# Shared expert of a mixture-of-experts layer computed for 512 tokens at a time, its results added by VectorE, and the last row one-hots made by GpSimd

## The chip, the cores and the metric

The kernel runs on one core of a Trainium2 chip. A core has five engines with their own instruction queues: TensorE (PE: matmuls; PEld are its weight loads), VectorE (DVE), ScalarE (ACT), GpSimd (POOL) and SyncE (SP, which here only issues transfers). The metric is the device time of one execution in microseconds (us); of each kernel several executions are timed and the median is given.

## The reference

Two transformer layers over x (4 batches of 512 tokens, 256 wide). The stretch that the change touches is the end of the first layer's attention and the first half of its feed-forward layer:

```
x = x + attention(...)                             # per batch of 512 tokens
h = layernorm(x)                                   # "hn"; transposed: "hT"
shared = (silu(h @ ws_gate) * (h @ ws_up)) @ ws_down     # 256 -> 128 -> 256, for every token
scores = sigmoid(h @ gate_w.T)                     # 16 experts
topk_w, topk_idx = top_k(scores, 2);  topk_w = topk_w / sum * 2.5
routed = sum over the two chosen experts e of  topk_w * (silu(h @ w_gate[e]) * (h @ w_up[e])) @ w_down[e]
x = x + routed + shared
```

After it come a second attention (on a context of 1024 tokens) and a second mixture of experts, which the change leaves alone.

## The kernel before

All is in float32 except small tables. The order of work on each engine is written out by hand; semaphores join the engines. Tokens are in 16 tiles of 128 (four per batch). PSUM has eight banks of 512 float32 columns. Six (`ring_psum`), and after `ring.grow()` all eight (also `acc_psum`), are given out in turn by `ring.take(pe, key)`; `ring.wait_done(eng, key)` waits until PE has filled the bank of that key, `ring.evacuated(key)` is the semaphore that says that it was read out, and a later `take` of the same bank waits for that.

**Attention, batches 0 to 3.** Per batch PE makes projections, scores and weighted sums; its last steps are the denominators, the output projection `out_projection(b)` (L650, 8 matmuls of 256 columns), which waits for `attnT` (two halves in the last batch, DVE L1796), and DVE's `add_attention(b)` (L1811), which adds it to `x`. Then DVE's `normalize(("h", b))` makes `hn` (L1694 to L1715), PE transposes it (`expert_norm_transposes`, L659), ACT copies it out as `hT` (L1302), PE's `router` (L668) forms the scores, ACT takes the exponential (L1367), DVE's `choose` (L1820 to L1844) picks two experts per token, PE's `ranks` (L677 to L682) counts the earlier tokens of each expert, and DVE's `place_choices` (L1857 to L1870) turns this into a row and a tile for each choice. For batches 0 to 2 all this lies under the attention of the next batch; for batch 3 there is no next batch.

**From there to the first expert slot.** DVE computes the experts' tiles (L1943 to L1951), then `rowhot` (a 128-wide one-hot in float16 for each tile and choice) and `tilehot` (L1933, L1939). The row one-hots of batches 0 to 2 are made by POOL (`row_onehots`, L1170) and those of batch 3 by DVE (L1955, 8 instructions). PE's `slot_sources` (L772) multiplies the two sets and so gets the list `source`: which token row stands in which row of the 47 slots of 128. DVE copies it out (L1965) and says `slots_ready` (L1968); POOL then gathers the rows with indirect transfers (L1194), and PE, ACT and DVE run the slots (`slot_turn` L786, `slot_up` L794, `slot_mid_turn` L801, `slot_down` L806), while SP stores results and loads the next stage's data.

**The shared expert** is worked on in 18 steps of one tile each (`shared_step(i)`, on PE and ACT): `shared_up` (L688: 2 matmuls of 256 columns, tokens on the partitions, gate and up side by side), ACT copies the up half (L1375) and takes the SiLU of the gate half (L1376), POOL multiplies them to `mid` (L1184), PE transposes `mid` (`shared_turn`, L695), ACT copies it out to `midT` (L1306), PE multiplies by the down weights (`shared_down`, L700), ACT copies that out to `ysb` (L1306), and POOL adds it to `x` (`add_shared`, L452). PE places steps 0 and 1 ahead of the last output projection, 2 to 5 behind it, and 6 to 17 behind the router of batch 3; the ranks come after step 9. A float32 matmul is two passes of the array in the trace, so it counts as two there.

## Time and profile before

| what | value |
|---|---|
| median of 3 runs | 961.08 us (959.7 to 966.11) |
| the profiled execution's own time | 963.05 us, its span 961.3 us |
| busy in the span | PE 84%, DVE 72%, ACT 47%, POOL 33% |
| mean granted TensorE clock | 0.92 of full speed |
| stretch of the shared expert | 368.9 to 412.6 us, with gaps |
| the slots | 422 to 508 us |

Times in the rows below are microseconds from the span's start. A row of a timeline merges neighbouring instructions of one line (x8: eight of them) and ends, in square brackets, with the engine's idle time before it and what ended it. "PEclk" is the clock that TensorE was granted: 1.00 is 2.4 GHz, 0.50 is 1.2 GHz.

### The profile page before, as it was taken

The numbers are of one execution on the slowest core, as the hardware profiler recorded it, in microseconds if no ns is written. First come the engines' busy times: TensorE is split into PE (matmuls) and PEld (weight loads), VectorE is DVE, ScalarE is ACT, GpSimd is POOL, SyncE is SP. The second block draws the span as 40 slices with busy tenths as digits, with TensorE's granted clock in tenths as the row PEclk, the third lists the DMA queues.
The fourth block names the chain that finished last, engine by engine and source line by source line (L and its number), as shares of the span: only waits on it lengthen the run. The fifth ranks groups of instructions, "written<-read, shape, count | busy, mean of one in ns | idle before, by whom it ended". The sixth has DMA issues, their size and how long they took to land.

```text
span 961.3 us, 13213 instructions
## 1 busy us (share of the span) xinstructions
PE 804.2 (84%) x4146; PEld 558.6 (58%) x4146; DVE 688.2 (72%) x1879; ACT 453.4 (47%) x903; POOL 314.9 (33%) x343
## 2 busy tenths in 40 slices
PE   4999999899989998859994798899965507999990
PEld 2654674376447545747782476566744406888870
DVE  5779778878886777555554835759688977777765
ACT  2377367546733672513331346272622306776750
POOL 2000010110010003465544581424241554676740
PEclk9999999999999999779996989999988557999995
DMA  7000001000000000719984510000000502665618
GB/s 260 23 1 23 23 1 43 3 23 23 1 1 1 23 2 0 285 51 288 287 213 146 183 50 1 0 23 1 23 0 1 217 5 63 205 211 180 240 52 273
DMA packets 47795, 82.89 MB, mean 86 GB/s; under 512 B 5648, under 2 KB 36368, under 8 KB 47472
## 3 DMA queue, kind: packets, MB, share of 16 engines
q1 hardware_dynamic: 39664, 60.15, 18.4%
q0 software_dynamic: 7632, 20.85, 7.4%
q10 hardware_dynamic: 432, 1.05, 0.3%
q8 instruction: 35, 0.57, 0.2%
q14 instruction: 32, 0.26, 0.1%
HBM read 60.14 MB, written 21.89 MB: 85 GB/s over the span
## 4 chain that ended last, share of the span: by engine, by line
PE 58%; DVE 22%; ACT 9%; issue 5%; POOL 3%; DMA 3%; SPq 0%; DVEq 0%; ACTq 0%; POOLq 0%
PE acc_psum L619 8%; PE ring_psum L607 6%; PE ring_psum L575 5%; PE ring_psum L560 4%; PE ring_psum L994 3%; PE ring_psum L794 2%; PE ring_psum L856 2%; PE ring_psum L587 2%; PE ring_psum L1016 2%; PE ring_psum L875 2%; PE ring_psum L806 2%; PE acc_psum L794 2%; PE ring_psum L650 2%; ACT h_parts L1647 2%; ACT h L1645 1%
## 5 line engine op out<-in xcount | busy, mean ns | idle before, releaser
L1779 DVE TENSOR_TENSOR psums<-psums,probs 128x1024 f32<-128x1024 f32 x80 | 98.0, 1224 | 17.8 <-ACT probs L1354 10.7
L1354 ACT ACTIVATE probs<-ring_psum,mbias,rkey 128x512 f32<-128x512 f32 x128 | 89.7, 779 | 31.8 <-issue 11.4
L619 PE MATMUL acc_psum<-probs,vals 128*64 128x512 f32 x384 | 96.3, 610 | 2.4 <-ACT probs L1354 2.4
L1170 POOL TENSOR_SCALAR rowhot<-iota,rrow 128x128 f16<-128x128 f32 x24 | 13.9, 600 | 173.7 <-DVE rtile L1870 173.7
L1266 POOL DMA_INDIRECT y_choices<-y,y_to x40 | 42.2, 1056 | 47.1 <-DVE y L2336 37.9
L1194 POOL DMA_INDIRECT xg<-h_rows,source x47 | 44.6, 950 | 37.9 <-PE ring_psum L786 33.9
L619 PEld LDWEIGHTS acc_psum<-probs,vals 128*64 128x64 f32 x384 | 24.0, 136 | 48.5 <-issue 42.0
L1354 ACT ACTIVATE probs<-ring_psum,lbias,rkey 128x512 f32<-128x512 f32 x64 | 44.5, 782 | 15.9 <-PE ring_psum L607 13.0
L1253 POOL DMA_INDIRECT xg<-l_rows,source x40 | 46.6, 1166 | 15.0 <-issue 9.4
L994 PE MATMUL ring_psum<-eT_parts,w_parts 128*128 128x320 f32 x288 | 48.3, 322 | 3.6 <-issue 2.2
L856 PE MATMUL ring_psum<-ctx_t,uT 128*128 128x512 f32 x100 | 48.5, 623 | 2.8 <-ACT uT L1447 1.6
L994 PEld LDWEIGHTS ring_psum<-eT_parts,w_parts 128*128 128x128 f32 x288 | 44.6, 197 | 7.6 <-issue 5.9
L560 PE MATMUL ring_psum<-xnT,wkv 128*128 128x512 f32 x96 | 47.4, 640 | 1.0 <-ACT xnT L1284 1.0
L1162 POOL TENSOR_TENSOR qs<-qn,rq 128x1024 f32<-128x1024 f32 x4 | 7.6, 1902 | 119.8 <-DVE rq L1676 119.8
L2324 DVE TENSOR_TENSOR h_parts<-h,h_parts 128x320 fp32r<-128x320 f32 x64 | 31.5, 492 | 20.1 <-ACT h_parts L1647 20.1
L875 PE MATMUL ring_psum<-ctx_n,cprobT 128*128 128x256 f32 x192 | 45.0, 389 | 0.8 <-ACT cprobT L1302 0.8
L607 PE MATMUL ring_psum<-qhi,khi 64*128 64x512 f32 x192 | 43.3, 446 | 2.3 <-ACT probs L1354 2.3
L575 PE MATMUL ring_psum<-wkv,xnT 128*128 128x256 f32 x192 | 43.4, 379 | 0.0
L575 PEld LDWEIGHTS ring_psum<-wkv,xnT 128*128 128x128 f32 x192 | 36.5, 190 | 8.4 <-issue 3.8
L1205 POOL DMA_INDIRECT yg<-y_rows,slot_u x32 | 30.4, 951 | 29.3 <-DMA y_rows<-ysb 13.2
L875 PEld LDWEIGHTS ring_psum<-ctx_n,cprobT 128*128 128x128 f32 x192 | 36.7, 196 | 5.8 <-ACT cprobT L1302 1.0
L607 PEld LDWEIGHTS ring_psum<-qhi,khi 64*128 64x128 f32 x192 | 18.2, 183 | 35.4 <-issue 28.8
(401 smaller groups left out, 2057.2 us busy)
## 6 DMA issues: line engine op xcount, KB each, us to landing
w<-in_w SPq DMA_DIRECT2D x32, 512.0 KB, 6.6
y_rows<-ysb SPq DMA_DIRECT2D x47, 128.0 KB, 4.2
ctx_in<-in_ctx SPq DMA_DIRECT2D x8, 512.0 KB, 3.9
e_gu<-in_e_gu SPq DMA_DIRECT2D x1, 4096.0 KB, 13.9
ctx_t<-in_ctxT SPq DMA_DIRECT2D x8, 512.0 KB, 5.7
ctx_n<-in_ctx SPq DMA_DIRECT2D x8, 512.0 KB, 5.5
y_choices<-zeros SPq DMA_DIRECT2D x1, 4096.0 KB, 15.6
y_both<-y_choices SPq DMA_DIRECT2D x16, 256.0 KB, 6.2
```

What stands on the lines that cost most here:

```text
L560: last = pe.matmul(bank, wkv[:, k, p * P:(p + 1) * P], xnT[:, g % 2, k, :], start=(k == 0), stop=(k == KC - 1))
L575: last = pe.matmul(bank[:, t * D:(t + 1) * D], xnT[:, g % 2, k, (2 * i + t) * P:(2 * i + t + 1) * P], w[:, k, :], start=(k == 0), stop=(k ...
L607: last = pe.matmul(ring.bank(("s", b, p, j, h)), keys[head, p, j * P:(j + 1) * P], queries[head, p, :], start=(n == 0), stop=(n == 2))
L619: last = pe.matmul(acc_psum[h * DH0:(h + 1) * DH0, m % 2, :], vals[:, j, (2 * p + h) * DH0:(2 * p + h + 1) * DH0], probs[:, n % NPROB, h, ...
L856: last = pe.matmul(bank, uT[:, k, s * P:(s + 1) * P], ctx_t[:, k, s, half * 512:(half + 1) * 512], start=(k == 0), stop=(k == KC - 1))
L875: last = pe.matmul(bank[:, 0:D], cprobT[:, n % 2, t * P:(t + 1) * P], ctx_n[:, n % B, t, :], start=(t == 0), stop=(t == CTB - 1))
L994: last = pe.matmul(bank[:, 0:CAP1], w1_parts[:, e % 2, wp, k * F1 + f * P:k * F1 + (f + 1) * P], eT_parts[:, e % 2, ep, k, :], start=(n == ...
L1194: pool.indirect_dma_start(xg[:, s % NXG, :], None, h_rows, bass.IndirectOffsetOnAxis(ap=source[:, s:s + 1], axis=0)).then_inc(gathered[s % ...
L1253: pool.indirect_dma_start(xg2[:, q % NXG1, :], None, l_rows, bass.IndirectOffsetOnAxis(ap=source[:, s:s + 1], axis=0)).then_inc(gathered2[ ...
L1266: pool.indirect_dma_start(y_choices, bass.IndirectOffsetOnAxis(ap=y_to[:, j:j + 1], axis=0), y2[:, j % 3, :], None).then_inc(y2_scattered[ ...
L1354: act.activation(probs[:, n % NPROB, h, :], ring.bank(key), ACT.Exp, bias=lbias[:, :] if j < TB else mbias[:, b, j - TB:j - TB + 1], scale ...
L1779: dve.tensor_tensor(dst, dst, src, ALU.add).then_inc(psums_added, 1)
```

## The change

The shared expert is worked on in four steps of 512 tokens. `shared_up(b)` forms gate and up with the 128 inner units on the partitions and 512 tokens in the columns (two banks, 4 matmuls of 512 columns); ACT takes the SiLU of the gate bank in one instruction; DVE multiplies it with the up bank, straight from PSUM, into `sh_mid`. Since the inner units already lie on the partitions, no transposition is needed: `shared_down(b)` takes slices of `sh_mid` as weights (4 matmuls of 256 columns into two banks), and DVE adds each bank to `x`, straight from PSUM. So PE's transposes, ACT's copies and all of POOL's work on the shared expert are gone. POOL makes the row one-hots of batch 3 too. The new order of the steps is in the diff; two definitions of semaphores, and a wait of ACT for them, are left out of it. Line numbers below the first hunk shift by up to 36.

```diff
@@ -295,12 +295,16 @@
         xg = place(at, "xg", [P, NXG, D])
+        shared_at = at[0]
         xgT = place(at, "xgT", [P, 3, D])
         silu = place(at, "silu", [P, 2, M0])
-        up = place(at, "up", [P, 2, M0])
         mid = place(at, "mid", [P, 2, M0])
         ysb = place(at, "ysb", [P, 3, D])
+        at = [shared_at]
+        sh_silu = place(at, "sh_silu", [P, 2, S])
+        sh_mid = place(at, "sh_mid", [P, 2, S])
@@ -446,17 +448,12 @@
-        def add_shared(pool, t):
-            ring.wait_evacuated(pool, ("sy", t))
-            pool.tensor_tensor(x[:, t, :], x[:, t, :], ysb[:, t % 2, :], ALU.add).then_inc(shared_added, 1)
         def combine(eng, link, n):
             eng.wait_ge(y_gathered[n % NYG], 32 * (n // NYG + 1))
-            if n == 0:
-                eng.wait_ge(shared_added, NT)
+            if n in (0, COMBINED_DVE):
+                ring.wait_evacuated(eng, ("sy", B - 1, 1))
             both = yg[:, n % NYG, :, :]
@@ -682,31 +679,24 @@
-            def shared_up(t):
-                bank = ring.take(pe, ("sgu", t))
-                for k in range(KC):
-                    last = pe.matmul(bank[:, 0:2 * M0], hT[:, k, t * P:(t + 1) * P], sh_gu[:, k, :],
-                                     start=(k == 0), stop=(k == KC - 1))
-                last.then_inc(unit_done, 1)
-            def shared_turn(t):
-                pe.wait_ge(shared_mid, t + 1)
-                bank = ring.take(pe, ("smT", t))
-                pe.transpose(bank[:, 0:P], mid[:, t % 2, :], ident[:, :]).then_inc(unit_done, 1)
-            def shared_down(t):
-                ring.wait_evacuated(pe, ("smT", t))
-                bank = ring.take(pe, ("sy", t))
-                pe.matmul(bank[:, 0:D], midT[:, t % 2, :], sh_dn[:, :], start=True, stop=True).then_inc(unit_done, 1)
-            def shared_step(i):
-                if i < NT:
-                    shared_up(i)
-                if 1 <= i <= NT:
-                    shared_turn(i - 1)
-                if i >= 2:
-                    shared_down(i - 2)
+            def shared_up(b):
+                for part, name in enumerate(("sg", "su")):
+                    bank = ring.take(pe, (name, b))
+                    for k in range(KC):
+                        last = pe.matmul(bank, sh_gu[:, k, part * M0:(part + 1) * M0], hT[:, k, b * S:(b + 1) * S],
+                                         start=(k == 0), stop=(k == KC - 1))
+                    last.then_inc(unit_done, 1)
+            def shared_down(b):
+                ring.wait_evacuated(pe, ("su", b))
+                for i in range(2):
+                    bank = ring.take(pe, ("sy", b, i))
+                    for t in range(2):
+                        last = pe.matmul(bank[:, t * D:(t + 1) * D], sh_mid[:, b % 2, (2 * i + t) * P:(2 * i + t + 1) * P], sh_dn[:, :],
+                                         start=True, stop=True)
+                    last.then_inc(unit_done, 1)
@@ -748,21 +738,18 @@
                 else:
-                    shared_step(0)
-                    shared_step(1)
+                    shared_up(0)
                 out_projection(b)
             ring.grow()
-            for i in range(2, 6):
-                shared_step(i)
+            shared_down(0)
+            shared_up(1)
             expert_norm_transposes(B - 1)
+            shared_down(1)
             router(B - 1)
-            for i in range(6, NT + 2):
-                shared_step(i)
-                if i == 9:
-                    ranks(B - 1)
+            shared_up(2)
+            ranks(B - 1)
+            shared_down(2)
+            shared_up(3)
@@ -776,6 +763,7 @@
             slot_sources(("source", 0), NSLOT0)
+            shared_down(3)
@@ -1177,15 +1165,7 @@
                     row_onehots(b - 1)
-            for t in range(NT):
-                ring.wait_evacuated(pool, ("sgu", t))
-                if t >= 2:
-                    ring.wait_done(pool, ("smT", t - 2))
-                pool.tensor_tensor(mid[:, t % 2, :], silu[:, t % 2, :], up[:, t % 2, :], ALU.mult).then_inc(shared_mid, 1)
-                if t >= 2:
-                    add_shared(pool, t - 2)
-            for t in (NT - 2, NT - 1):
-                add_shared(pool, t)
+            row_onehots(B - 1)
             pool.wait_ge(slots_ready, 1)
@@ -1366,24 +1346,12 @@
-            def shared_step(i):
-                if i < NT:
-                    key = ("sgu", i)
-                    ring.wait_done(act, key)
-                    if i >= 2:
-                        act.wait_ge(shared_mid, i - 1)
-                    act.activation(up[:, i % 2, :], ring.bank(key)[:, M0:2 * M0], ACT.Copy)
-                    act.activation(silu[:, i % 2, :], ring.bank(key)[:, 0:M0], ACT.Silu).then_inc(ring.evacuated(key), 1)
-                if 1 <= i <= NT:
-                    t = i - 1
-                    if t >= 2:
-                        ring.wait_done(act, ("sy", t - 2))
-                    copies_part(("smT", t), midT[:, t % 2, :], P)
-                if i >= 2:
-                    t = i - 2
-                    if t >= 2:
-                        act.wait_ge(shared_added, t - 1)
-                    copies_part(("sy", t), ysb[:, t % 2, :], D)
+            def shared_silu(b):
+                if b >= 2:
+                    ring.wait_evacuated(act, ("su", b - 2))
+                ring.wait_done(act, ("sg", b))
+                act.activation(sh_silu[:, b % 2, :], ring.bank(("sg", b)), ACT.Silu).then_inc(ring.evacuated(("sg", b)), 1)
@@ -1415,13 +1383,12 @@
                     keys(g + 3)
-            for i in range(6):
-                shared_step(i)
+            shared_silu(0)
+            shared_silu(1)
             expert_norm_turned(B - 1)
             router_exp(B - 1)
-            for i in range(6, NT + 2):
-                shared_step(i)
+            shared_silu(2)
+            shared_silu(3)
             for i in range(NSLOT0 + 3):
@@ -1869,6 +1834,23 @@
+            def shared_multiply(b):
+                ring.wait_evacuated(dve, ("sg", b))
+                ring.wait_done(dve, ("su", b))
+                if b >= 2:
+                    ring.wait_done(dve, ("sy", b - 2, 1))
+                dve.tensor_tensor(sh_mid[:, b % 2, :], sh_silu[:, b % 2, :], ring.bank(("su", b)),
+                                  ALU.mult).then_inc(ring.evacuated(("su", b)), 1)
+            def add_shared(b):
+                for i in range(2):
+                    key = ("sy", b, i)
+                    ring.wait_done(dve, key)
+                    xs = x[:, TB * b + 2 * i:TB * b + 2 * i + 2, :].rearrange("p t d -> p (t d)")
+                    dve.tensor_tensor(xs, ring.bank(key), xs, ALU.add).then_inc(ring.evacuated(key), 1)
             normalize(0)
@@ -1923,9 +1905,15 @@
                     key_low(g + 3)
+                else:
+                    shared_multiply(0)
                 add_attention(b)
             normalize(("h", B - 1))
+            shared_multiply(1)
+            add_shared(0)
+            add_shared(1)
             choose(B - 1)
+            shared_multiply(2)
             place_choices(B - 1)
@@ -1950,10 +1938,6 @@
             link(ins)
-            for t in range(TB * (B - 1), NT):
-                for k in range(2):
-                    last = dve.tensor_scalar(rowhot[:, t, k, :], iota[:, :], rrow[:, t, k:k + 1], None, ALU.is_equal)
-            last.then_inc(rowhot_ready, 1)
             link(dve.tensor_copy(rtile16[:, :, :], rtile[:, :, :]))
@@ -1966,6 +1950,9 @@
             dve.tensor_copy(eslot[:, 0:1], eslot_i[:, 0:1]).then_inc(slots_ready, 1)
+            shared_multiply(3)
+            add_shared(2)
+            add_shared(3)
```

The three places of the order on which most rests (engine, operation, output<-inputs; the waits of a row in brackets). First **PE, from the last batch's denominators on**; `sh_gu` are the shared expert's gate and up weights, `sh_dn` its down weights, `wout` the output projection's. Before:

```order
L688 MATMUL ring_psum<-sh_gu,hT 128x256 [waits evacuated1]
L688 MATMUL ring_psum<-sh_gu,hT 128x256
L695 MATMUL ring_psum<-ident,mid 128x128 [waits evacuated2,shared_mid]
L650 MATMUL ring_psum<-wout,attnT 128x256 [waits attn_evacuated,evacuated3]
L650 MATMUL ring_psum<-wout,attnT 128x256 x3
L650 MATMUL ring_psum<-wout,attnT 128x256 [waits attn_evacuated,evacuated4]
L650 MATMUL ring_psum<-wout,attnT 128x256 x3
L688 MATMUL ring_psum<-sh_gu,hT 128x256 [waits evacuated5]
L688 MATMUL ring_psum<-sh_gu,hT 128x256
```

And with the change:

```order
L687 MATMUL ring_psum<-hT,sh_gu 128x512 [waits evacuated0]
L687 MATMUL ring_psum<-hT,sh_gu 128x512
L687 MATMUL ring_psum<-hT,sh_gu 128x512 [waits evacuated1]
L687 MATMUL ring_psum<-hT,sh_gu 128x512
L647 MATMUL ring_psum<-wout,attnT 128x256 [waits attn_evacuated,evacuated2]
L647 MATMUL ring_psum<-wout,attnT 128x256 x3
L647 MATMUL ring_psum<-wout,attnT 128x256 [waits attn_evacuated,evacuated3]
L647 MATMUL ring_psum<-wout,attnT 128x256 x3
L697 MATMUL ring_psum<-sh_dn,sh_mid 128x256 [waits evacuated4,evacuated1]
L697 MATMUL ring_psum<-sh_dn,sh_mid 128x256
L697 MATMUL ring_psum<-sh_dn,sh_mid 128x256 [waits evacuated5]
L697 MATMUL ring_psum<-sh_dn,sh_mid 128x256
L687 MATMUL acc_psum<-hT,sh_gu 128x512 x4
```

The output projection no longer stands behind a matmul that waits for `shared_mid`, which POOL sets; four matmuls of 512 columns stand before it instead of four of 256 and a transpose, and a `shared_down` and a `shared_up` follow it.

Then **PE, around the router of batch 3** (`gate_w` is the router, `chosen` the ranks' input). Before, with most of the four steps 6 to 9 left out:

```order
L659 MATMUL ring_psum<-ident,hn 128x128 [waits evacuated2]
L659 MATMUL ring_psum<-ident,hn 128x128 x3
L668 MATMUL ring_psum<-gate_w,hT 128x16 [waits evacuated3,evacuated2,evacuated1]
L668 MATMUL ring_psum<-gate_w,hT 128x16 x7
L688 MATMUL ring_psum<-sh_gu,hT 128x256 [waits evacuated4]
L688 MATMUL ring_psum<-sh_gu,hT 128x256
L695 MATMUL ring_psum<-ident,mid 128x128 [waits evacuated5,shared_mid]
...
L700 MATMUL acc_psum<-sh_dn,midT 128x256 [waits evacuated7,evacuated3]
L677 MATMUL ring_psum<-chosen,before 128x64 [waits evacuated0,picks_ready]
L679 MATMUL ring_psum<-earlier,ones 128x64
L682 MATMUL ring_psum<-earlier,ones 128x16
```

And with the change:

```order
L656 MATMUL ring_psum<-ident,hn 128x128 x3
L697 MATMUL ring_psum<-sh_dn,sh_mid 128x256 [waits evacuated2,evacuated7]
L697 MATMUL ring_psum<-sh_dn,sh_mid 128x256
L697 MATMUL ring_psum<-sh_dn,sh_mid 128x256 [waits evacuated3]
L697 MATMUL ring_psum<-sh_dn,sh_mid 128x256
L665 MATMUL ring_psum<-gate_w,hT 128x16 [waits evacuated4,evacuated1,evacuated0]
L665 MATMUL ring_psum<-gate_w,hT 128x16 x7
L687 MATMUL ring_psum<-hT,sh_gu 128x512 [waits evacuated5]
L687 MATMUL ring_psum<-hT,sh_gu 128x512
L687 MATMUL acc_psum<-hT,sh_gu 128x512 [waits evacuated6]
L687 MATMUL acc_psum<-hT,sh_gu 128x512
L674 MATMUL acc_psum<-chosen,before 128x64 [waits evacuated7,picks_ready]
```

The first four rows, a `shared_down`, now stand between the transposes of `hn` and the router; behind the router one `shared_up`, and then the ranks, where four whole steps stood.

Last, **DVE, around the row one-hots of batch 3**. Before:

```order
L1950 TENSOR_TENSOR rtile<-rtile,dest_f 128x32 [waits dve_step]
L1951 TENSOR_SCALAR dest_f<-rtile 128x32 [waits dve_step]
L1955 TENSOR_SCALAR rowhot<-iota,rrow 128x128 [waits dve_step]
L1955 TENSOR_SCALAR rowhot<-iota,rrow 128x128 x7
L1957 CAST rtile<-rtile 128x32
L1933 TENSOR_TENSOR tilehot<-iota,rtile 128x32x47 [waits dve_step]
```

And with the change:

```order
L1938 TENSOR_TENSOR rtile<-rtile,dest_f 128x32 [waits dve_step]
L1939 TENSOR_SCALAR dest_f<-rtile 128x32 [waits dve_step]
L1941 CAST rtile<-rtile 128x32 [waits dve_step]
L1921 TENSOR_TENSOR tilehot<-iota,rtile 128x32x47 [waits dve_step]
L1927 TENSOR_TENSOR tilehot<-tilehot,token 128x32x47 [waits dve_step]
```

The eight row one-hots are gone from DVE; on POOL they now follow the eight of batch 2 as `row_onehots(B - 1)`, which waits for the last row of `place_choices`.

## Rows read from the trace of the kernel before

**Rows 1.** the page, the chain that ended last: its shares by engine.

```profile
PE 58%; DVE 22%; ACT 9%; issue 5%; POOL 3%; DMA 3%; SPq 0%; DVEq 0%; ACTq 0%; POOLq 0%
```

**Rows 2.** timeline of PE: start, us, engine, line, operation, count, [idle before].

```profile
368.91 1.99 PE L688 MATMUL ring_psum<-sh_gu,hT 128*128 128x256 f32 x8
373.61 0.33 PE L695 MATMUL ring_psum<-ident,mid 128*128 128x128 f32 x1 [2.70 <-POOL mid L1184]
373.77 5.31 PE L650 MATMUL ring_psum<-wout,attnT 128*128 128x256 f32 x16
...
387.48 1.78 PE L659 MATMUL ring_psum<-ident,hn 128*128 128x128 f32 x8 [2.77 <-DVE hn L1715]
390.00 3.56 PE L668 MATMUL ring_psum<-gate_w,hT 128*128 128x16 f32 x16 [0.73 <-issue]
```

**Rows 3.** timeline of DVE, the same stretch.

```profile
379.12 0.69 DVE L1811 TENSOR_TENSOR x_res<-ring_psum,x_res 128x512 f32<-128x512 f32 x1 [1.21 <-PE ring_psum L650]
...
393.86 0.20 DVE L1820 TENSOR_SCALAR score<-rexp 128x64 f32<-128x64 f32 x1 [6.43 <-ACT rexp L1367]
...
401.62 0.22 DVE L1857 TENSOR_TENSOR ptmp<-pick,ring_psum 128x64 f32<-128x64 f32 x1 [2.42 <-PE ring_psum L682]
...
408.90 2.89 DVE L1955 TENSOR_SCALAR rowhot<-iota,rrow 128x128 f16<-128x128 f32 x8
...
411.91 1.73 DVE L1933 TENSOR_TENSOR tilehot<-iota,rtile 128x1504 f16<-128x1504 f16 x1
...
418.62 0.15 DVE L1968 CAST eslot<-eslot_i 128x1 f32<-128x1 int32 x1
423.00 0.42 DVE L1972 COPY xgT<-acc_psum 128x256 f32<-128x256 f32 x1 [4.22 <-PE acc_psum L786]
```

**Rows 4.** timeline of PE in the batches before the last.

```profile
148.83 1.09 PE L659 MATMUL ring_psum<-ident,hn 128*128 128x128 f32 x8
...
153.91 1.96 PE L668 MATMUL ring_psum<-gate_w,hT 128*128 128x16 f32 x16
...
183.01 0.20 PE L677 MATMUL ring_psum<-chosen,before 128*128 128x64 f16 x1 [1.85 <-DVE earlier L1844]
...
190.22 3.60 PE L560 MATMUL ring_psum<-xnT,wkv 128*128 128x512 f32 x8
...
273.10 0.20 PE L677 MATMUL ring_psum<-chosen,before 128*128 128x64 f16 x1 [1.86 <-DVE earlier L1844]
```

**Rows 5.** windows of DVE: stretch, its length, busy (instructions), PEclk, DMA share, GB/s.

```profile
379.92:387.43 7.51, 7.06 (x23) 1.00 0.00 0
231.66:237.07 5.41, 4.96 (x25) 1.00 0.00 0
393.86:399.20 5.34, 4.86 (x26) 0.62 0.98 423
178.54:182.96 4.42, 3.94 (x28) 1.00 0.00 2
401.62:404.41 2.79, 2.51 (x11) 1.00 1.01 435
186.76:188.76 2.00, 1.73 (x10) 1.00 0.00 0
```

**Rows 6.** windows of PE, the same columns.

```profile
374.10:377.40 3.30, 3.30 (x10) 0.50 0.01 2
387.90:397.80 9.90, 9.16 (x34) 0.50 0.98 374
275.10:278.40 3.30, 3.27 (x7) 0.50 0.01 2
```

**Rows 7.** the tile rowhot on POOL: duration ns min/median/max, first and last start.

```profile
L1170 POOL TENSOR_SCALAR rowhot<-iota,rrow x24: 593/601/618, 188.9 to 372.5; 128x128 f16<-128x128 f32 x24
L1242 POOL TENSOR_SCALAR rowhot<-iota,rrow x10: 590/594/4783, 776.3 to 787.0; 128x128 f16<-128x128 f32 x10
```

**Rows 8.** the chain in order of time, in the slots: start, us, what.

```profile
452.09 6.76 DMA xg<-h_rows,source
```

4 lines of the change are left out of this document (removed).

## Prediction

> **What bounds the kernel now.** I read the page first. Its chain of waits is 58% PE and 22% DVE [rows 1], an average over stages, so the stretch of the change has to be read by itself, with the timelines of PE and DVE side by side. They show one chain from 371 to 423, and each link is to be found in them. PE should start the output projection when `attnT` is there, but a transpose queued ahead of it stood idle for 2.70 us, until POOL's `mid`; the 16 passes then took 5.31 us, where passes of the same 256 columns just before ran at 8 in 1.99 [rows 2]. The windows of PE tell why: the granted clock was 0.50 (1.2 GHz) from 374.1 to 377.4 [rows 6]. DVE's second addition began at 379.12 [rows 3]; the normalization ran to 387.43 [rows 5]; PE's transposes and router took to 393.56, again at the low clock [rows 2, 6]; `choose` began at 393.86, `place_choices` at 401.62 after 2.42 us of waiting for the ranks, the row one-hots at 408.90, the tile one-hots at 411.91, `slots_ready` came at 418.77, and the first slot's rows were copied at 423.00 [rows 3]. The shared expert itself is on none of these links. What counts is where it stands in front of them in a queue, and what it does to the engines beside them.
>
> **What POOL does to DVE.** The windows of DVE set three pieces beside the same pieces of earlier batches, when POOL was idle: the normalization took 7.51 against 5.41 us, `choose` 5.34 against 4.42, `place_choices` 2.79 against 2.00 [rows 5]. The instructions are the same, so the difference, 3.8 us, comes with POOL's shared-expert work, which the change removes.
>
> **The parts and their sum** (a plus is time saved).
>
> a) *Output projection.* PE is free at 368.91 [rows 2]. Now come 8 passes of 512 columns, 3.6 us by 8 of them elsewhere in 3.60 [rows 4], to 372.5. `attnT`'s first half is ready by then, and PE has not been idle, so I take the high clock: 16 passes at 8 in 1.7 (1.99 less the last one's latency) are 3.4, to 375.9. DVE adds until 376.8 (0.2 hand-off, 0.69), against 379.81: **+3.0**. DVE's new multiplication (512 columns from PSUM, priced as the addition, 0.69) lies before the first bank is full; ACT's SiLU (one instruction) lies beside PE's second half of `shared_up`. If that cover were gone, DVE's 0.69 would be added. With the low clock in all of the projection, +3.0 becomes -0.4.
>
> b) *Normalization* with POOL silent: 7.51 to 5.41 [rows 5], **+2.1**. It ends at 382.3. Meanwhile PE has one `shared_down` (1.7) and one `shared_up` (3.6) to 381.2, so it idles for about 1.1 us where it idled for 2.77 [rows 2].
>
> c) *Transposes to `choose`*: 6.43 us before (387.43 to 393.86). In batch 1, at the high clock, the transposes took 1.09 and the router 1.96, against 1.78 and 3.56 here [rows 4, 2]. The change puts a `shared_down` between them, 8 passes, 1.7 us at the high clock. 1.1 + 1.7 + 2.0 + 0.3 of hand-offs is 5.1: **+1.3**. ACT's two copies of `hT` and DVE's four additions to `x` lie under that `shared_down` and the router. At the low clock the same is 1.8 + 3.4 + 3.6 + 0.3 = 9.1, or -2.7.
>
> d) *`choose`* 5.34 to 4.42 [rows 5], **+0.9**.
>
> e) *Ranks.* DVE waited 2.42 us [rows 3] because PE stood in four whole steps. One `shared_up` (3.6) is over before `choose` is (4.4), so only DVE's multiplication, 0.7, stands between: **+1.7**. Behind it `shared_down(2)` and `shared_up(3)` have the whole DVE stretch to run in.
>
> f) *`place_choices`* 2.79 to 2.00, less a copy of 0.1 that only the last batch makes: **+0.7** [rows 5].
>
> g) *Row one-hots.* DVE loses 408.90 to 411.71, **+2.8** [rows 3]. POOL needs 8 times 0.60 = 4.8 us [rows 7], from the end of `place_choices` on, beside a DVE chain of 4.5 us (404.41 to 408.90). The two disturb each other. From above: nothing lost beyond what POOL's old work cost there. From below: each of some eight DVE instructions waits for a whole one-hot, 8 x 0.6 = 4.8. The nearest row is the normalization, 2.1 us over some eleven small instructions beside a similarly busy POOL, 0.2 each, so 1.5 for eight; POOL's old work stood beside this chain as well, so I take two thirds of it for already paid: **-0.5**.
>
> h) *From the tile one-hots to `slots_ready`*, 6.86 us. PE can multiply only when POOL's one-hots are there too. I expect two or three of them left when DVE starts the tile one-hots: **-0.5**, between +0.4 (POOL done) and -2.3 (rival 3).
>
> i) *First slots.* The last multiplication, four additions (3.5 us of DVE) and `shared_down(3)` (3.4 at the low clock) fall into the 4.2 us in which DVE waits for the first gather [rows 3]. They reach 0 to 0.9 us beyond; against that PE is at work earlier and may get its clock back sooner, up to 1.5. **0**. In the slots themselves nothing changes.
>
> PE's own work on the shared expert falls little (16 steps of 6.5 passes of 256 columns, 22 us, to four of 8 of 512 and 8 of 256, 21 us); that buys nothing by itself. The sum is 3.0 + 2.1 + 1.3 + 0.9 + 1.7 + 0.7 + 2.8 - 0.5 - 0.5 = **11.5 us**. The profiled execution took 963.05, 2.0 above the median of 961.08; from the one the sum gives 951.6, from the other 949.6. I take 950.
>
> **The row against the rule.** The additions that POOL loses cost DVE 3.8 us in rows 5, and I counted both directions small in g and h. The Trainium skill (SBUF — State Buffer, "Who interferes with whom") says that a VectorE instruction with two SBUF inputs and a GpSimd instruction that reads SBUF exclude one another for a whole instruction. By that rule, the stretched rows agree, and the long instruction of rows 7 does too; it speaks against this change, since the moved one-hots read SBUF right beside such VectorE instructions. What it would make of the time is rival 3.
>
> **Rivals.**
>
> 1. *The sum above*, 950. For it: every term is a difference of two rows. Chance 0.55.
>
> 2. *The clock falls after all* before the transposes. Gaps of 1.85 and 1.86 us before the ranks of batches 1 and 2 [rows 4] had different ends: behind the second the clock was 0.50 for 3.3 us [rows 6], behind the first not. Here the gap is 1.1. If it falls for 3.3 us, 1.7 are lost (951.5); if it stays low through the router and `shared_up(2)`, as it did for 9.9 us before [rows 6], c goes from +1.3 to -2.7 and the ranks come 2 us later: 5.5 saved in all, **956**. Chance 0.24.
>
> 3. *POOL's one-hots come last.* One such instruction took 4783 ns beside DVE's long one-hots at 777 [rows 7], eight times its 0.6. If the three left over are locked out during both tile one-hots and then by the next comparison, the multiplication starts up to 3.3 us after the tile one-hots; some 1.0 of it is free, since DVE has other work until shortly before 418.62 [rows 3]. h becomes -2.3, **952**. Chance 0.10.
>
> 4. *The change does not do what it says for DVE*: its stretched instructions have another cause than POOL. Then b, d and f, 3.7 us, go: **954**. Chance 0.07. Against it: the same instructions, three times, and POOL idle each time that they are short.
>
> 5. *Slower.* The slots move their data close to the limit, and one gather stall of 6.76 us at 452 is on the chain [rows 8]. If the slots, which now start elsewhere in their order of banks, meet two more of these, 13.5 us eat the 11.5: **963**. It decides from the second one on; there is no sign of what would cause them. Chance 0.04.
>
> **Range and chances.** The unknown bounds of a, g, h and i are about 3 us either way around 950, the run-to-run spread is some 2, and rivals 2 to 4 lie at 951.5 to 956: 945.5 to 956 leaves out about 2 in 10. A measurement of this kernel can tell about 1%, 9.6 us, from no change. The line at 951.5 lies just above the forecast: faster by over 1% 0.60 (most of rival 1, part of 2 and 3, since the terms were rounded down), within 1% 0.37, slower by over 1% 0.03.
>
> **What would show it.** In the changed profile: PEclk 1.00 from 369 to 381, no idle of PE ahead of the output projection; the normalization at 5.4 us; the router at 2.0 us (3.6 says rival 2); `choose` at 4.4; less than 1 us of DVE waiting before `place_choices`; tile one-hots at about 400; PE's slot multiplication within 1 us of them (more says rival 3); `slots_ready` at about 407; the slots as long as before, some 86 us. I am wrong if the clock is low at the router, or if the time saved by 407 is given back behind it.

## The result and the profile after

The changed kernel takes **944.5 us** (median of 4 runs, 943.81 to 948.95) against 960.58 us for the kernel before (4 runs, 959.7 to 966.11). The ratio is 0.9832, 95% interval 0.9804 to 0.986: 16.1 us less, where 11 were forecast. 944.5 lies 1.0 us below the predicted range. The whole interval lies more than 1% below 1, and the direction and most links of the chain came as forecast.

Two lines of the page after, the busy times and the granted clock in 40 slices:

```profile
PE 790.8 (84%) x4098; PEld 545.3 (58%) x4098; DVE 688.7 (73%) x1883; ACT 438.9 (47%) x843; POOL 301.4 (32%) x319
PEclk9999999999999999989997999999978558999995
```

The shares hardly differ from those before (PE 84%, DVE 72%, ACT 47%, POOL 33%): an edit worth 1.7% of the time is invisible in them. It is seen in the timeline of PE after, which answers to [rows 2]:

```profile
367.38 3.70 PE L687 MATMUL ring_psum<-hT,sh_gu 128*128 128x512 f32 x8
370.92 3.62 PE L647 MATMUL ring_psum<-wout,attnT 128*128 128x256 f32 x16
374.37 1.89 PE L697 MATMUL ring_psum<-sh_dn,sh_mid 128*128 128x256 f32 x8
...
380.84 1.09 PE L656 MATMUL ring_psum<-ident,hn 128*128 128x128 f32 x8 [1.14 <-DVE hn L1680]
...
383.50 1.85 PE L665 MATMUL ring_psum<-gate_w,hT 128*128 128x16 f32 x16
...
401.48 1.46 PE L759 MATMUL ring_psum<-tilehot,rowhot 128*128 128x47 f16 x32 [5.31 <-POOL rowhot L1158]
```

The projection starts without a gap behind the shared expert's 8 passes and takes 3.62 us for its 16, where it took 5.31. The gap before the transposes is 1.14 us (2.77 before), the transposes take 1.09 (1.78), the router 1.85 (3.56). The windows of PE after (stretch, length, busy, PEclk, DMA share, GB/s) give the clock, answering to [rows 6]:

```profile
374.10:377.40 3.30, 3.30 (x15) 1.00 0.00 0
380.00:399.00 19.00, 13.71 (x59) 1.00 0.89 359
400.00:409.00 9.00, 6.10 (x44) 0.50 0.15 46
```

The timeline of DVE after, answering to [rows 3]:

```profile
385.65 0.20 DVE L1785 TENSOR_SCALAR score<-rexp 128x64 f32<-128x64 f32 x1 [1.25 <-ACT rexp L1347]
...
390.61 0.21 DVE L1822 TENSOR_TENSOR ptmp<-pick,acc_psum 128x64 f32<-128x64 f32 x1
...
396.65 1.73 DVE L1921 TENSOR_TENSOR tilehot<-iota,rtile 128x1504 f16<-128x1504 f16 x1
...
402.98 0.21 DVE L1949 CAST source<-ring_psum 128x47 uint32<-128x47 f32 x1 [0.65 <-PE ring_psum L759]
...
408.50 0.42 DVE L1959 COPY xgT<-acc_psum 128x256 f32<-128x256 f32 x1
```

DVE no longer waits for the ranks (the 0.54 us between `choose` and 390.61 are its shared multiplication), the tile one-hots start at 396.65 instead of 411.91, and it waits 0.65 us for PE's slot multiplication, which waited for POOL's one-hots. The stretches between these landmarks are the table on which all that follows rests. Each length is the difference of two starts or ends in the timelines; "again" is the same kernel taken once more, and the last slot stands for the start of its last matmul. The names of the other columns are those of the experiments below.

| stretch, us | before | again | after | again | e1 | e2 | e4 | e5 |
|---|---|---|---|---|---|---|---|---|
| shared `up` starts at | 368.91 | 371.48 | 367.38 | 369.15 | 368.17 | 370.17 | 369.86 | 368.44 |
| to end of `x` addition | 10.90 | 10.90 | 7.89 | 7.88 | 7.88 | 7.34 | 7.88 | 7.88 |
| normalization | 7.62 | 7.61 | 5.52 | 5.53 | 5.52 | 8.26 | 7.13 | 6.45 |
| to `choose` | 6.43 | 6.20 | 4.86 | 4.86 | 4.86 | 4.64 | 6.54 | 4.86 |
| `choose` | 5.34 | 5.42 | 4.42 | 4.41 | 4.42 | 5.41 | 4.42 | 4.42 |
| to `place_choices` | 2.42 | 2.58 | 0.54 | 0.55 | 0.54 | 2.99 | 0.55 | 0.54 |
| `place_choices` | 2.71 | 2.70 | 2.00 | 2.00 | 2.00 | 2.70 | 1.99 | 2.00 |
| to tile one-hots | 7.58 | 7.68 | 4.04 | 4.06 | 5.39 | 7.59 | 4.05 | 4.05 |
| to `slots_ready` | 6.86 | 6.86 | 6.73 | 6.72 | 5.93 | 6.85 | 6.72 | 6.72 |
| sum of the eight | 49.86 | 49.95 | 36.00 | 36.01 | 36.54 | 45.78 | 39.28 | 36.92 |
| first copy of gathered rows | 4.23 | 4.28 | 5.12 | 5.12 | 5.13 | 4.24 | 5.12 | 5.13 |
| from there to the last slot | 85.80 | 86.49 | 83.40 | 84.92 | 82.36 | 86.81 | 84.64 | 83.21 |

Two takes of one kernel agree within 0.25 us in every stretch as far as `slots_ready`, so these lengths can be compared to tenths even where whole runs scatter by 5 us. The span shrank by 19.2 us (961.3 to 942.1): the start, 1.5 (it lies anywhere from 367.4 to 371.9 in kernels that are alike until then, so it is scatter); the eight stretches, **13.86**; the first copy, -0.9; the slots, 2.4; behind the slots, 2.3. The two profiled executions stand 2.5 us above and 0.7 below their medians, which is the rest of the way to 16.1.

### The profile page after: what moved, and what is told of

The parts are those of the page before. It is cut to its first block, busy times and chain, and to the rows that moved or that the text cites. A ratio compares the mean times of both kernels' runs of the same rounds, so it can differ in the third digit from the quotient of the medians.

```text
span 942.1 us, 12961 instructions
## 1 busy us (share of the span) xinstructions
PE 790.8 (84%) x4098; PEld 545.3 (58%) x4098; DVE 688.7 (73%) x1883; ACT 438.9 (47%) x843; POOL 301.4 (32%) x319
## 4 chain that ended last, share of the span: by engine, by line
PE 57%; DVE 20%; ACT 9%; issue 7%; POOL 4%; DMA 3%; SPq 0%; DVEq 0%; ACTq 0%; POOLq 0%
PE acc_psum L616 8%; PE ring_psum L604 6%; PE ring_psum L572 5%; PE ring_psum L557 4%; PE ring_psum L982 3%; PE ring_psum L844 2%; PE ring_psum L782 2%; PE ring_psum L584 2%; PE ring_psum L1004 2%; PE ring_psum L794 2%; PE acc_psum L782 2%; PE ring_psum L863 2%; ACT h_parts L1612 2%; ACT h L1610 1%; DVE prod L2128 1%
## 5 line engine op out<-in xcount | busy, mean ns | idle before, releaser
L1158 POOL TENSOR_SCALAR rowhot<-iota,rrow 128x128 f16<-128x128 f32 x32 | 22.6, 724 | 194.8 <-DVE rtile L1835 194.8
```

## Experiments

The theory was the prediction's: the gain comes from links of one chain, half of them PE's queue and clock, half of them POOL beside DVE. The rivals: the moved one-hots carry it, or POOL has nothing to do with it.

**The two kernels again**, beside each other on one chip.

> The kernel before, once more, for a second trace. Between the first traces of before and of the change the span fell by 19.2 us: 1.5 ahead of the shared expert (368.91 against 367.38), 13.9 from there to slots_ready, 1.4 in the slots, 2.4 behind them. If the 1.5 ahead of it and the 2.4 behind it are only differences between executions (theory A), this trace starts the shared expert and runs the stretch behind the slots anywhere within some 3 us of the first, while the stretch to slots_ready is again 49.9 within 0.3. If they belong to the change (theory B: other code, other banks), this trace repeats 368.9 and 453.3 for the two outer stretches within 0.5 us.

> The changed kernel, once more, for a second trace. Theory A (the outer 3.9 us are differences between executions): the outer stretches vary here as they do between the two traces of before, and the stretch from the shared expert's first matmul to slots_ready is again 36.0 within 0.3. Theory B (they belong to the change): 367.4 and 451.0 come again within 0.5 us.

966.28 and 946.36 us (one run each), and the "again" columns: 49.95 and 36.01 us to `slots_ready`. The stretches are properties of the kernels. The start of the shared expert scatters, as theory A has it. The stretch behind the slots does not: 452.5 and 452.3 us before, 450.2 and 449.4 after, so theory B fits it better; the last section comes back to it. The kernel before had a median of 963.9 on this chip (17 runs, 958.56 to 966.9).

**e1, the row one-hots of the last batch back on DVE**, the rest as changed.

```diff
 (DVE, ahead of the cast of rtile)
+            for t in range(TB * (B - 1), NT):
+                for k in range(2):
+                    last = dve.tensor_scalar(rowhot[:, t, k, :], iota[:, :], rrow[:, t, k:k + 1], None, ALU.is_equal)
+            last.then_inc(rowhot_ready, 1)
 (POOL)
-            row_onehots(B - 1)
```

> The changed kernel with the row one-hots of the last batch made by DVE again, all else as changed. Theory A (moving them to POOL is worth their whole time on DVE, since POOL's one-hots hardly disturb DVE and end 1.2 us behind the tile one-hots, of which DVE waits 0.65): DVE gains 8 one-hots without POOL's disturbance, 8 x 0.29 = 2.3 us, and loses the 0.65 of waiting and about 0.3 of stretched instructions: 1.4 us slower than the change, 946. Theory B (the prediction's price for POOL beside DVE, 1.5 us, is right and something else gave the gain): DVE's chain gets 1.5 us back for the 2.3 that it pays: less than 1 us of difference, 944.5 to 945.

948.5 us (6 runs), ratio 0.986 (0.9836 to 0.9883), which cannot be told from the changed kernel's; only the stretches can. Timeline of DVE in e1:

```profile
397.00 1.66 DVE L1942 TENSOR_SCALAR rowhot<-iota,rrow 128x128 f16<-128x128 f32 x8
...
398.78 1.73 DVE L1920 TENSOR_TENSOR tilehot<-iota,rtile 128x1504 f16<-128x1504 f16 x1
400.54 1.73 DVE L1926 TENSOR_TENSOR tilehot<-tilehot,token 128x1504 f16<-128x1504 f16 x1
402.19 0.93 DVE L1947 TENSOR_TENSOR ecmp<-etiles,iota 128x752 f32<-128x752 f32 x1
```

The kernel before at the same place, two rows of DVE and one of POOL:

```profile
413.68 2.13 DVE L1939 TENSOR_TENSOR tilehot<-tilehot,token 128x1504 f16<-128x1504 f16 x1
415.72 1.46 DVE L1960 TENSOR_TENSOR ecmp<-etiles,iota 128x752 f32<-128x752 f32 x1
...
412.03 4.36 POOL L452 TENSOR_TENSOR x_res<-x_res,ysb 128x256 f32<-128x256 f32 x2 [0.52 <-ACT ysb L1306]
```

The same eight instructions that took 2.89 us in [rows 3] take 1.66 when POOL is silent. The stretch up to the tile one-hots is 5.39 us instead of 7.58, and the one behind them 5.93 instead of 6.86, though e1 has every DVE instruction there that the kernel before has. So POOL's silence is worth 2.2 + 0.9 us here, and the move of the one-hots only 36.54 - 36.00 = **0.5 us** (less than theory A's 1.4; under 1, as theory B has it, but not for its reason): DVE gains 1.35 ahead of the tile one-hots and gives 0.8 of it back behind them. POOL's one-hots after, in its timeline and then by their tile (ns min/median/max, first and last start; [rows 7] before):

```profile
392.79 8.63 POOL L1158 TENSOR_SCALAR rowhot<-iota,rrow 128x128 f16<-128x128 f32 x8 [21.19 <-DVE rtile L1835]
```

```profile
L1158 POOL TENSOR_SCALAR rowhot<-iota,rrow x32: 593/600/2597, 187.7 to 398.8; 128x128 f16<-128x128 f32 x32
```

It takes 8.63 us for what takes 4.64 alone, and ends at 401.42, 1.2 us behind the tile one-hots. DVE's own chain up to 396.65 loses only 0.2 us to it (3.82 us of e1 without its one-hots, 4.04 here).

**e2, the old kernel with only its step 1 moved behind the last output projection.**

```diff
                     shared_step(0)
-                    shared_step(1)
                 out_projection(b)
             ring.grow()
-            for i in range(2, 6):
+            for i in range(1, 6):
```

> The kernel before with one thing changed: shared step 1, whose transpose waits for POOL's product, stands behind the last output projection instead of ahead of it. Theory A (the gain of 3.0 us at the output projection is the queue position, 1.4 of wait and 1.6 of clock): the projection's 16 passes follow step 0 with no gap longer than the wait for attnT (0.4 to 1.4 us), in 3.6 us instead of 5.3; 2 to 3 us faster than before, 958. Theory B (the clock falls anyway because POOL and ACT leave PE idle before the transpose): the passes take 5.3 us again and only up to 1.4 us are gained, 959.5.

960.48 us (12 runs, 956.85 to 965.79) beside 963.9 for the kernel before, ratio 0.997 (0.9949 to 0.999). Timeline of PE in e2:

```profile
372.69 1.97 PE L650 MATMUL ring_psum<-wout,attnT 128*128 128x256 f32 x8 [1.39 <-DVE attnT L1795]
374.82 1.96 PE L650 MATMUL ring_psum<-wout,attnT 128*128 128x256 f32 x8 [0.16 <-DVE attnT L1795]
...
385.83 1.09 PE L659 MATMUL ring_psum<-ident,hn 128*128 128x128 f32 x8 [2.13 <-DVE hn L1714]
```

The queue position alone gives 3.56 us on the first link (a gap of 1.39 us no longer takes the clock away, as 2.70 had), and the transposes run at full clock. The clock falls only later, in the router. The move costs 0.64 in the normalization, which now has more of POOL's work beside it, and 0.6 before `place_choices`: 4.1 us to `slots_ready` in all. So this part needs no new shape of the shared expert; the other 9.8 us of the change do not come from it.

**e4 and e5, POOL busy again beside the normalization**, in the changed kernel: 14 additions of two 128x128 tiles (e4) or 11 one-hots (e5), into a buffer that is overwritten later.

```diff
+            ring.wait_done(pool, ("wo", B - 1, 1))
+            (e4) 14 x pool.tensor_tensor(target, iota[:, :], ident[:, :], ALU.add)
+            (e5) 11 x pool.tensor_scalar(target, iota[:, :], rrow[:, 0, 0:1], None, ALU.is_equal)
             row_onehots(B - 1)
```

> The changed kernel, with 14 useless additions of POOL (two inputs in SBUF, 128x128, 0.46 us each as its old products were) from the output projection's end on, over the last normalization. Theory A (POOL's instructions stretched DVE's): the normalization's 5.5 us become 6.5 to 7.5 again, and the stretch from the shared expert's first matmul to slots_ready grows from 36.0 to 37 to 38. Theory B (the stretch has another cause, such as PE or ACT reading beside it): 5.5 and 36.0 stay.

> The same place and about the same time of POOL, but 11 one-hots (tensor_scalar, one input tensor in SBUF and a scalar of each partition, 0.58 us each) instead of additions. In the changed kernel, eight of them stood beside DVE's chain and that chain was hardly stretched, while POOL took 8.6 us for 4.6 us of work. Theory A (who gives way depends on POOL's instruction: one-hots do, additions do not): the normalization stays within 0.3 us of 5.5, and POOL's one-hots stretch instead. Theory B (it depends on DVE's instructions only, and those of the normalization give way to any POOL work): 6.5 to 7.5 as with the additions.

950.38 and 947.97 us (one run each, so only the stretches count). Rows of POOL, DVE and PE in e4, then of POOL and PE in e5, from their timelines:

```profile
377.10 5.95 POOL L1171 TENSOR_TENSOR rowhot<-iota,ident 128x128 f16<-128x128 f32 x14 [3.02 <-PE ring_psum L647]
...
381.45 0.38 DVE L1645 TENSOR_TENSOR nwt<-nwt 128x4 f32<-128x4 f32 x1
...
384.93 1.71 PE L656 MATMUL ring_psum<-ident,hn 128*128 128x128 f32 x8 [2.76 <-DVE hn L1686]
386.43 3.00 PE L697 MATMUL ring_psum<-sh_dn,sh_mid 128*128 128x256 f32 x8
```

```profile
375.69 6.57 POOL L1171 TENSOR_SCALAR rowhot<-iota,rrow 128x128 f16<-128x128 f32 x11 [3.03 <-PE ring_psum L647]
...
382.82 1.09 PE L656 MATMUL ring_psum<-ident,hn 128*128 128x128 f32 x8 [2.07 <-DVE hn L1686]
```

e4 puts 1.61 of the 2.10 us back: DVE operations on four elements take 0.38 us instead of 0.16, and POOL hardly gives way (0.43 us an addition). It puts more back than that: the longer normalization lets PE idle for 2.76 us, its clock falls, and the way to `choose` grows from 4.86 to 6.54. The granted clock is 0.60 from 384.9 to 386.7 there. That is rival 2's mechanism, with POOL as its trigger. e5, with one-hots of nearly the same total length (6.57 us for 5.95), costs 0.93, just short of its theory B, and its gap of 2.07 us leaves the clock alone. POOL's work beside DVE is thus a cause, shown by adding it in the normalization; the two loads, which differ in kind and in number, differ in price by a factor of 1.7.

For `choose` the trace of the kernel before holds a comparison of its own. Rows of PE, DVE and POOL before, and then the last row's counterpart after:

```profile
393.40 2.05 PE L688 MATMUL ring_psum<-sh_gu,hT 128*128 128x256 f32 x4
...
396.85 0.36 DVE L1840 TENSOR_TENSOR pick<-iota,idxf 128x64 f32<-128x64 f32 x2
...
397.42 0.45 POOL L1184 TENSOR_TENSOR mid<-silu,up 128x128 f32<-128x128 f32 x1 [11.43 <-ACT silu L1376]
...
397.51 1.69 DVE L1844 TENSOR_TENSOR earlier<-earlier,chosen 128x16 f16<-128x16 f16 x4
```

```profile
389.30 0.77 DVE L1809 TENSOR_TENSOR earlier<-earlier,chosen 128x16 f16<-128x16 f16 x4
```

PE works on the shared expert from 393.40 on, and DVE's instructions up to 397.4 take what they take after the change; the first that stand beside POOL take 1.69 us for 0.77, which is all that `choose` lost. So PE is not what stretches them.

**e6, the last `shared_down` left out.** This kernel leaves out the shared expert's result for the last 512 tokens; its last multiplication stands behind `add_shared(2)`, and `combine` waits for the third step's sum instead of the fourth's.

```diff
             slot_sources(("source", 0), NSLOT0)
-            shared_down(3)
 (DVE)
+            add_shared(2)
             shared_multiply(3)
-            add_shared(2)
-            add_shared(3)
```

> The changed kernel without the last shared_down and its two additions (it leaves out the shared expert's result for the last 512 tokens). PE has nothing to do between the source list and the first gather. Theory A (shared_down(3) costs 0.9 us at the first slot but brings the clock back earlier, and so gives the 1.5 us by which the slots were shorter): the first copy of a slot's rows comes 4.2 us behind slots_ready instead of 5.1, the clock is low until 11 us behind it or later as before (10.0 in the old kernel, 6.9 in the changed one), and the time from slots_ready to the last slot is back at 90 to 91. Theory B (the slots' time is set by their transfers, and the clock does not matter): 87.5 to 89.

952.23 us (one run). Timeline of PE in e6:

```profile
409.26 0.66 PE L773 MATMUL ring_psum<-ident,xg 128*128 128x128 f32 x2 [3.97 <-DMA xg<-h_rows,source]
...
411.22 2.07 PE L781 MATMUL acc_psum<-e_gu,xgT 128*128 x4 [0.19 <-issue]
...
413.51 1.91 PE L781 MATMUL ring_psum<-e_gu,xgT 128*128 x4
```

The first copy of gathered rows comes 4.24 us behind `slots_ready`, as before the change; so `shared_down(3)` and its additions cost the first slot 0.9 us. But without them PE idles until 409.26 and the first experts run at half clock until 415.8, 10.1 us behind `slots_ready` (9.9 before); with the change the clock is back 6.4 and 6.8 us behind it. So the first `slot_down` comes 11.1 us behind `slots_ready` in e6 and 11.0 and 11.1 before, but 9.9 and 10.1 after: `shared_down(3)`, which itself runs at half clock, brings the clock back in time for the experts and is worth 1.0 us there. From `slots_ready` to the last slot e6 takes 92.29 us, more than the 90 to 91 of theory A; what lies beyond the 1.0 us is scattered waits later in the slots (below), and with one run of it e6 cannot be called slower as a whole.

**e7, e7b, e8, e10: useless matmuls where PE idles**, to hold the clock. e7 puts 11 matmuls (22 passes) ahead of the slot multiplication, e7b 5 (10 passes); e8 is e7b with DVE's last multiplication ahead of its wait for the source list; e10 adds 44 more in the gap behind the slots.

```diff
                 bank = ring.take(pe, key)
+                if key[1] == 0:
+                    for i in range(NWARM):
+                        pe.matmul(bank, sh_gu[:, 0, 0:M0], hT[:, 0, 0:S], start=True, stop=True)
+                    pe.wait_ge(rowhot_ready, B)
+                    pe.wait_ge(tilehot_ready, 1)
...
-            pe.wait_ge(rowhot_ready, B)
-            pe.wait_ge(tilehot_ready, 1)
             slot_sources(("source", 0), NSLOT0)
 (e8, DVE)
+            shared_multiply(3)
             ring.wait_done(dve, ("source", 0))
...
-            shared_multiply(3)
             add_shared(2)
 (e10, PE, ahead of the wait in turn_first(0))
+                            pe.matmul(bank[:, 0:P], ones[:, :], iota[:, :], start=True, stop=True)
```

> The changed kernel with 11 matmuls of 512 columns without use (22 passes, 4.8 us) in PE's idle time between shared_up(3) and the source list, into the bank that the list then takes. Theory A (the clock falls because PE is idle for 5.3 us there): the clock stays at 2.4 GHz through shared_down(3) and the first slots, shared_down(3) takes 1.9 instead of 3.6 us, the first rows are copied 4.2 us behind slots_ready instead of 5.1; 1.5 to 2 us are gained to the end of the slots. Theory B (the first slots wait for their gathers only): 1 us at most.

> As e7_warm, with 5 matmuls instead of 11: a pass of 512 columns takes 0.43 us, so the 22 passes of that run took 9.6 us and held up the source list by 3.5 us. Ten passes take 4.3 us of the 5.3 us of idle. Theory A (the clock at the last shared_down makes the 0.9 us of delay at the first slot): from the first shared matmul to slots_ready 36.0 as in the changed kernel, the first copy 4.0 us behind slots_ready as in e7_warm, 88 to 89 us from slots_ready to the last slot. Theory B (PE's matmuls without use disturb something on the way): over 36.3.

> As e7b_warm5, and DVE's last multiplication stands ahead of its wait for the source list, where it idled for 0.65 us. Theory A (what ends last ahead of the slots is the gather): slots_ready comes 0 to 0.1 us later, shared_down(3) starts 1.1 us earlier, and the first copy is again some 3.9 us behind slots_ready: no gain over e7b_warm5, about 1 us faster than the changed kernel, 943.5. Theory B (the additions still stood in front of the first copy): another 0.5 to 1 us.

> As e8_warm_multiply, and 44 matmuls of 128 columns without use (88 passes, 9.4 us) in PE's idle time of 11 us between the last slot and the context attention, where the clock has been low for the first 5 us of work in every trace. Theory A (the low clock is on the chain there): the context scores of the first two tiles run at 2.4 GHz, the 37 us from the last slot to the first context result become 34.5 to 35.5; 2 us faster than e8_warm_multiply, 941.5. Theory B (DVE's maxima and ACT's exponentials set that stretch): under 0.5 us.

e7: 948.42 us (one run); its 22 passes took 9.60 us, longer than I had priced them, and held the source list up by 3.5. e7b: 947.8 (one run); e8: 947.79 (5 runs, 943.6 to 948.32), ratio 0.9816 (0.9793 to 0.9839), which cannot be told from the changed kernel's 0.9832, where 943.5 us was expected; e10: 949.75 (4 runs), 0.9847 (0.9822 to 0.9872). Timeline of PE in e7b:

```profile
398.31 4.46 PE L760 MATMUL ring_psum<-hT,sh_gu 128*128 128x512 f32 x10
...
405.89 1.13 PE L698 MATMUL ring_psum<-sh_dn,sh_mid 128*128 128x256 f32 x4 [1.13 <-DVE sh_mid L1847]
406.86 1.03 PE L698 MATMUL acc_psum<-sh_dn,sh_mid 128*128 128x256 f32 x4
408.75 0.41 PE L778 MATMUL acc_psum<-ident,xg 128*128 128x128 f32 x2 [0.87 <-DMA xg<-h_rows,source]
...
410.73 2.07 PE L786 MATMUL ring_psum<-e_gu,xgT 128*128 x4 [0.54 <-issue]
```

The clock is held up to there: `shared_down(3)` takes 2.2 us where it took 4.0, `slots_ready` comes at 35.51 instead of 36.00, and the first copy 4.01 behind it. But PE then has little to do while it waits for the gathers, and the clock falls after all: the first expert's matmuls, 1.03 us at full clock, take 2.07 here at a granted clock of 0.50, and the clock is low at the first experts of e7, e8 and e10 too (1.60, 1.82 and 1.44 us, and 1.92, 1.85 and 1.91 for the second). The changed kernel has its low clock earlier, under `shared_down(3)`, and gets the high one back within its first expert (1.47 and 1.68 us), so that the second takes 1.03. So the first `slot_down` comes 10.4 to 10.5 us behind `slots_ready` in the four kernels with fillers, against 9.9 and 10.1 in the changed kernel. What the filler won ahead of the slots was lost at their start; what a clock held through the first gathers would give, these runs do not tell. (In e8 `slots_ready` comes 0.3 us later than in e7b, where at most 0.1 was expected.)

Behind the first `slot_down` the kernels do not differ in order: to the last slot's it is 77.8 and 79.1 us after, 78.2 and 78.8 before, 80.3 in e6, 77.1 in e1, 77.5 to 79.0 with fillers. Most slots follow each other every 1.63 us with PE at work all the time, and what is added, 3.8 to 7.0 us in all, is scattered over a handful of slots that differ from trace to trace. In e10:

```profile
497.51 9.99 PE L836 MATMUL ring_psum<-iota,ones 128*128 128x128 f32 x88
510.95 0.69 PE L839 MATMUL ring_psum<-ident,un 128*128 128x128 f32 x2 [3.44 <-DVE un L2012]
512.20 3.75 PE L860 MATMUL ring_psum<-ctx_t,uT 128*128 128x512 f32 x4 [0.56 <-ACT uT L1428]
```

The filler ended 3.44 us too early, the clock fell in what was left of the gap, and the scores behind it ran as slowly as ever. It gained nothing (2 us were expected); whether a filler that fits would, was not tried.

**e9, the one-hots moved to POOL in the old kernel**, behind its shared-expert work.

```diff
             for t in (NT - 2, NT - 1):
                 add_shared(pool, t)
+            row_onehots(B - 1)
 (DVE)
-            for t in range(TB * (B - 1), NT):
-                for k in range(2):
-                    last = dve.tensor_scalar(rowhot[:, t, k, :], iota[:, :], rrow[:, t, k:k + 1], None, ALU.is_equal)
-            last.then_inc(rowhot_ready, 1)
```

> The kernel before with the last batch's row one-hots moved to POOL, behind its shared-expert work, and nothing else changed. Theory A (the move pays only because the other part of the change empties POOL): POOL is busy until 412 there, its eight one-hots follow, locked out in part by DVE's tile one-hots, and end at 417 to 420, so that the source list is 2 to 5 us late; from the shared expert's first matmul to slots_ready 49 to 53 instead of 49.9. Theory B (DVE's 2.9 us are gained in any case): 47 to 48.

969.46 us (one run; the kernel before, 964.25 beside it, 9 runs). Timelines of POOL and DVE in e9:

```profile
412.26 2.29 POOL L452 TENSOR_TENSOR x_res<-x_res,ysb 128x256 f32<-128x256 f32 x1
414.51 1.93 POOL L1184 TENSOR_TENSOR mid<-silu,up 128x128 f32<-128x128 f32 x1
...
419.72 4.64 POOL L1170 TENSOR_SCALAR rowhot<-iota,rrow 128x128 f16<-128x128 f32 x8
...
425.92 0.21 DVE L1962 CAST source<-acc_psum 128x47 uint32<-128x47 f32 x1 [7.22 <-PE acc_psum L772]
```

POOL's addition, 0.72 us alone, takes 2.29 beside DVE's tile one-hots, the one-hots come only at 419.72, DVE waits 7.22 us for the source list, and `slots_ready` comes 54.48 us behind the start instead of 49.9, past even the 53 of theory A. The move of the one-hots is a loss of 4.6 us without the other half of the change and a gain of 0.5 with it.

## Why the prediction was right, and where it was not

| term | forecast | measured | what showed it |
|---|---|---|---|
| a, output projection | 3.0 | 3.01 | 10.90 to 7.89; queue position alone, e2: 3.56 |
| b, normalization | 2.1 | 2.10 | 7.62 to 5.52; put back by e4 |
| c, transposes to `choose` | 1.3 | 1.57 | 6.43 to 4.86; router 1.85 |
| d, `choose` | 0.9 | 0.92 | 5.34 to 4.42 |
| e, ranks | 1.7 | 1.88 | 2.42 to 0.54 |
| f, `place_choices` | 0.7 | 0.71 | 2.71 to 2.00 |
| g, row one-hots | 2.3 | **3.54** | 7.58 to 4.04; e1 |
| h, to `slots_ready` | -0.5 | **+0.13** | 6.86 to 6.73; e1 |
| sum | 11.5 | 13.86 | again: 13.94 |

Of the 2.36 us between the sums, 1.24 are g's, 0.63 h's, and 0.49 those of a to f.

**The step that failed is g, and h with it.** The mechanism was named (POOL beside DVE) but sized wrongly in both directions. I let the moved one-hots stretch DVE's chain by 1.5 us and held two thirds of that for paid already, a net -0.5. Measured, without the one-hots: the chain took 4.57 us before (404.33 to 408.90), 3.61 in e1 with POOL silent (393.39 to 397.00), and the moved one-hots add 0.2. That is +0.7 where -0.5 stood. In h the same: with POOL silent the stretch is 0.9 us shorter (its long comparison takes 0.93 us in e1), which I had as "POOL done, +0.4" at most; the late one-hots took 0.8 of it back. The one-hots of DVE had 1.2 of their 2.89 us from POOL as well. So "what POOL does to DVE" is not 3.8 us but 2.1 + 0.9 + 0.7 + 2.2 + 0.9 = **6.8** (before against e1). POOL is shown by itself only in the normalization (e4, e5), and in `choose` PE is excluded; in the other pieces ACT's and PE's shared-expert work is gone in e1 as well, so that it is POOL there is argued from DVE instructions stretched beside it. The missing 3.1 lie in the pieces between `place_choices` and `slots_ready`, which no earlier batch has: there was no undisturbed twin in the trace, and I took them as undisturbed.

In c, PE's three steps took 4.51 us from the first transpose to the router's end (380.84 to 385.35) where I had added up 4.8: each starts before the one ahead has ended.

**Rule and row.** The Trainium skill (SBUF — State Buffer, "Who interferes with whom") has it that a VectorE instruction with two SBUF inputs and a GpSimd instruction that reads SBUF lock one another out for a whole instruction, and that the order of issue, not the shape, decides who blocks. The trace agrees as to the lock: DVE's 0.16 becomes 0.38 in e4, POOL's one-hots 2.04 and 2.60 us for 0.60 after, beside tile one-hots of 1.73. No run varies the order of issue by itself. The prediction used it against the change in rival 3, with POOL as the one that waits, and so it came: at the tile one-hots the long instructions were DVE's and the one waiting was POOL, but off the chain for all but 0.65 us.

**Rivals.** Rival 2 (the clock falls) did not come about: the gap was 1.14 us, and the window of PE shows 1.00 up to 399. e4 shows that it was real: 1.6 us more of normalization and it falls. Rival 3 came about in part: just as it says, three one-hots were left at the tile one-hots and were let through one by one. But PE's slot multiplication began only 1.3 us behind the tile one-hots, and DVE had other work for half of that, so it cost 0.8 of the 3.3 us bounded. Rival 4 is refuted by e4 and e5 for the normalization, and made unlikely for `choose` by the rows beside them. Rival 5's stalls did not come: the slots took 83.4 and 84.9 us, 1.6 to 2.4 less than before. `slots_ready` came at 403.4 for the 407 named, 1.5 of it by the earlier start.

**i, nothing behind `slots_ready`.** The first copy came 0.9 us later, the upper end of what i allowed, and yet the first `slot_down` came 1.0 us earlier behind `slots_ready`, since `shared_down(3)` brings the clock back (e6). So the two amounts of i were 0.9 against 1.8 to 1.9, and they do not cancel: i is +1.0, not 0. From `slots_ready` to the last slot it is 88.5 and 90.0 us after against 90.0 and 90.8 before; the rest of that difference is within what the slots scatter. Behind the slots the traces differ by 2.3 to 2.9 us more, which the prediction put at nothing. About 1.6 of it lie at one place, last section, and the other 0.7 to 1.3 are not explained.

So of the 5.1 us between the forecast of 11 and the measured 16.1, 0.4 are the rounding of the sum, 2.4 the eight stretches (g and h above all) and 1.0 is i. The 1.3 that are left are no more than what the traces differ by behind the slots, and no run ties that to the change. Without them the time would lie at 945.8, just inside the range: g, h and i were too small by themselves, and a part that may be chance took the time over the edge.

## To other kernels

When an engine is silenced beside another, do not compare only the pieces that have an undisturbed twin: every instruction of the other engine in that stretch is suspect, and here the unseen part was nearly half. Look at an engine's idle gaps before its arithmetic: in e4, 1.6 us of stretched DVE work lengthened one gap, and the clock made 3.3 us of it. A clock that is held by useless work is worth nothing if it falls again before the useful work has started, as it did at the first experts of e7, e7b, e8 and e10. And a moved piece is worth what the receiving engine has free at that moment: the same eight instructions gained 0.5 us with the shared work gone from POOL and lost 4.6 behind it.
